# The first mixture-of-experts layer computed sparsely: rows scattered to their two experts by indirect DMA, in chunks of 128 rows and two halves of the batch

## The chip, the core and the metric

The kernel runs on one core of a Trainium2 chip. A core has TensorE (PE, matmuls and transposes into PSUM), VectorE (DVE), ScalarE (ACT), GpSimd (POOL) and SyncE (SP, which here only issues DMAs); they run side by side and meet at semaphores. The metric is the device time of one execution in microseconds, lower is better; each version is executed several times and the median is used.

## What is computed

Two blocks, each a cross-attention and a mixture of 8 experts with the two best experts per token, on x of 16 x 128 rows of 128 numbers. Only the first mixture changes (`xt` is the normalised x, 2048 rows; 8 experts, hidden width 256):

```python
x = x + _L0_xattn_ref(_layernorm(x), ctx_768, Wq, bq, Wk, bk, Wv, bv)
# _L0_ffn_ref:
logits = xt @ Wg
probs = softmax(logits)
topw, topi = top_k(probs, 2)
topw = topw / sum(topw)
combine = sum(one_hot(topi, E) * topw[..., None], axis=1)
h = relu(einsum('nd,edf->enf', xt, W1))
y = einsum('enf,efd->end', h, W2)
out = einsum('ne,end->nd', combine, y)
x = x + out
x = x + _L1_xattn_ref(_layernorm(x), ...)   # 16 heads
x = x + _L1_ffn_ref(_layernorm(x), ...)     # 8 experts, width 512, two best
```

## The kernel before

The 16 samples ("tiles", 128 rows each, `xs[:, t, :]`) are worked in 4 groups of GT = 4 tiles. Every engine has its own program; the order on each is that in which the code is written, and an engine stands still at a semaphore wait with all that is queued behind it.

Stage A is the first attention of a group (`a_project_k`, `a_project_qv`, `a_scores`, `a_transpose`, `a_attend` on PE; `a_norm`, `a_shift`, `a_sum`, `a_add` on DVE). Stage B is the first mixture. `b_logits`, `b_shift` and `b_route` give each row eight weights `w0`, six of them zero. Then all 8 experts run over all rows of the group: `hidden(g, e)` multiplies the transposed rows by `W1` of expert e as three matmuls of split 32-bit parts for each of two halves of the hidden width, 512 columns each (`mm_parts`, line 457); ACT applies relu (line 970); `output(g, e)` multiplies by `W2` in 8 matmuls of 128 columns; DVE adds the weighted result to `xs` (line 1271). The loop body `experts(g, g + 1)` on each engine puts stage A of the next group between the experts of this one. After the last group `first_q` projects the first queries of stage C, and `scores(0, 0, 0)` opens stage C, the second attention, 16 turns of one tile each. Stage D is the second mixture.

The layer norms need a power on POOL (line 356): DVE writes the variance, POOL raises it, DVE scales the rows (line 1167). SP issues all plain DMAs in one row; a load of 64 KB takes the same route as one of 2 MB. `value_load` (line 308) reads a number from SBUF into a register of an engine; before, each engine does this once, near the end of the program.

## Time and profile before

| | |
|---|---|
| median of 3 runs | 453.18 us (451.52 to 453.22) |
| profiled execution, own time | 454.02 us |
| its span, first to last instruction | 452.3 us |
| PE busy | 413.3 us (91%) |
| DVE busy | 318.8 us (70%) |
| ACT busy | 251.4 us (56%) |
| POOL busy | 103.7 us (23%) |
| stage A of group 0 and first keys | 8 to 28 us |
| stage B (with A of groups 1 to 3) | 28 to 162 us |
| stage C | 162 to 378 us |
| stage D | 378 to 452.3 us |

The profile records each instruction with its start and length, what released it when it had waited, each DMA from its issue to its landing, and the clock that TensorE was granted. Busy shares are means over stages that have different limits, so the stage has to be looked at, not the sum.

### The profile page before, as it was taken

The page shows a single profiled execution, that of the slowest core. Times are in us where ns is not written, and L with a number is a line of the kernel's source. Part 1 is how long each engine was busy: PE and PEld are TensorE (multiplying, and loading weights), DVE is VectorE, ACT ScalarE, POOL GpSimd, SP SyncE. Part 2 cuts the span into 40 slices and gives each one's busy share as a digit, 9 for nine tenths or more (in the row PEclk, how much of TensorE's full clock was granted, in tenths as well). Part 3 has the DMA queues.
Part 4 walks back from the last instruction along what each step waited for, and adds up shares of the span by engine and source line. Part 5 has one row for each costly group of instructions (what it writes and reads, how often), then busy time and mean ns, then how long its engine had stood idle before and what let it go on. Part 6 is the DMA issues. An engine that isn't in the chain of part 4 may idle for free.

```text
span 452.3 us, 10093 instructions
## 1 busy us (share of the span) xinstructions
PE 413.3 (91%) x3512; PEld 352.0 (78%) x3512; DVE 318.8 (70%) x941; ACT 251.4 (56%) x705; POOL 103.7 (23%) x185
## 2 busy tenths in 40 slices
PE   2989999999979979999999999999999898977797
PEld 1758998988979968888888888888888775757576
DVE  2355766676666467788888888888887786748664
ACT  1554443443424356688767678777678665840323
POOL 1440010010121541221324332233431126202200
PEclk9989999999989988999999999999999999999999
DMA  6910002700000000000000000000000000000003
GB/s 186 322 48 17 2 1 78 312 0 17 0 0 1 10 1 2 10 1 3 11 1 10 1 6 7 2 2 0 1 3 1 1 2 2 1 1 0 1 2 94
DMA packets 8410, 13.16 MB, mean 29 GB/s; under 512 B 1288, under 2 KB 6768, under 8 KB 7856
## 3 DMA queue, kind: packets, MB, share of 16 engines
q1 hardware_dynamic: 8368, 12.61, 8.5%
q8 instruction: 25, 0.41, 0.4%
q14 instruction: 17, 0.14, 0.1%
HBM read 11.56 MB, written 1.05 MB: 28 GB/s over the span
## 4 chain that ended last, share of the span: by engine, by line
PE 54%; issue 25%; ACT 10%; DVE 8%; POOL 1%; DMA 1%; SPq 1%; POOLq 0%; DVEq 0%; ACTq 0%
PE ps L457 46%; ACT pb L1019 9%; PE ps L605 6%; DVE qk L1439 1%; DVE qk L1356 1%; DMA bv0r<-in_bv 1%; DVE xng L1167 1%; SPq L262 1%; DVE qT L1356 1%; ACT pb L1117 1%; POOL rstd L356 1%; DVE kT L1356 0%; DVE xs L1271 0%; PE ps L852 0%; PE ps L657 0%
## 5 line engine op out<-in xcount | busy, mean ns | idle before, releaser
L356 POOL TENSOR_TENSOR rstd<-var,neghalf 128x4 f32<-128x4 f32 x29 | 29.4, 1015 | 236.8 <-DVE var L1161 236.8
L1019 ACT ACTIVATE pb<-ps,nmax 128x128 f32<-128x128 f32 x256 | 78.8, 396 | 3.1 <-DVE nmax L1324 3.1
L457 PEld LDWEIGHTS ps<-w,hid 128*128 128x128 f32 x512 | 63.2, 195 | 3.3 <-issue 0.7
L457 PE MATMUL ps<-w,hid 128*128 128x128 f32 x512 | 63.8, 279 | 0.5 <-DVE xs L1271 0.5
L970 ACT ACTIVATE hid<-ps 128x512 f32<-128x512 f32 x64 | 37.9, 597 | 42.7 <-PE ps L457 39.9
L1271 DVE SCALAR_TENSOR_TENSOR xs<-ps,w,xs 128x128 f32 (+1 forms) x128 | 36.0, 344 | 28.0 <-PE ps L457 25.8
L1347 DVE TENSOR_TENSOR pb<-pb,psums 128x512 f32<-128x512 f32 x64 | 48.5, 758 | 2.2
L1324 DVE TENSOR_REDUCE nmax<-ps 128x4 f32<-128x512 f32 x64 | 41.2, 686 | 9.9 <-PE ps L457 9.9
L1011 ACT COPY pb<-ps 128x512 f32<-128x512 f32 x48 | 26.8, 590 | 31.1 <-PE ps L605 31.1
L605 PE MATMUL ps<-ident,pb 128*128 128x128 f32 x256 | 36.1, 284 | 0.5 <-DVE pb L1347 0.5
L457 PE MATMUL ps<-pb,v 128*64 128x128 f32 x512 | 35.2, 279 | 1.4 <-DVE pb L1331 1.4
L457 PEld LDWEIGHTS ps<-pb,v 128*64 128x64 f32 x512 | 27.5, 137 | 7.1 <-issue 3.4
L605 PEld LDWEIGHTS ps<-ident,pb 128*128 128x128 f32 x256 | 28.1, 143 | 5.4 <-DVE pb L1347 1.5
L1019 ACT ACTIVATION_READ_ACCUMULATOR pb<-ps,nmax 128x1 f32 x128 | 32.1, 251 | 0.0
L457 PE MATMUL ps<-wo,headsT 128*128 128x128 f32 x256 | 31.3, 275 | 0.7 <-issue 0.7
L457 PEld LDWEIGHTS ps<-wo,headsT 128*128 128x128 f32 x256 | 29.8, 192 | 0.9 <-issue 0.9
L457 PE MATMUL ps<-xTh,w1h 128*128 128x512 f32 x64 | 29.2, 456 | 0.2 <-DVE xTl L1249 0.2
L1336 DVE TENSOR_REDUCE psums<-pb 128x4 f32<-128x512 f32 x32 | 22.0, 686 | 8.0 <-ACT pb L1019 7.5
L1117 ACT COPY pb<-ps 128x1024 bf16<-128x1024 bf16 x8 | 7.6, 1022 | 34.0 <-PE ps L852 34.0
L457 PE MATMUL ps<-xTl,w1h 128*128 128x512 f32 x64 | 26.0, 406 | 0.0
L457 PE MATMUL ps<-xTh,w1l 128*128 128x512 f32 x64 | 25.8, 404 | 0.0
L457 PE MATMUL ps<-qk 64*128 64x128 f32 x256 | 19.5, 293 | 4.6 <-ACT pb L1019 4.6
(239 smaller groups left out, 876.4 us busy)
## 6 DMA issues: line engine op xcount, KB each, us to landing
w<-in_W SPq DMA_DIRECT2D x2, 1024.0 KB, 9.3
ewis<-in_ewi SPq DMA_DIRECT2D x1, 2048.0 KB
ewos<-in_ewo SPq DMA_DIRECT2D x1, 2048.0 KB
xs<-in_x SPq DMA_DIRECT2D x4, 256.0 KB, 11.3
out_x<-xs SPq DMA_DIRECT2D x4, 256.0 KB, 2.9
ctxg<-in_ctxT SPq DMA_DIRECT2D x4, 192.0 KB, 2.9
ctxg<-in_ctxT SPq DMA_DIRECT2D x7, 96.0 KB, 2.1
wq<-in_Wq SPq DMA_DIRECT2D x1, 512.0 KB, 8.9
```

What stands on the lines that cost most here:

```text
L356: pool.tensor_tensor(rstd[:], var[:], neghalf[:], ALU.pow).then_inc(sem("ln_rstd"), 1)
L457: return pe.matmul(dst, lhsT, rhs, start=start, stop=stop)
L605: last = pe.transpose(ps[4 + a][:, h, :], prob[2 * u + a][:, h, :], ident[:])
L970: last = act.activation(hidB[e % 2][f], ps[F0 * (e % 2) + f][:].rearrange("p t n -> p (t n)"), ACT.Relu)
L1011: act.copy(probT[2 * u + a][:], ps[4 + a][:]).then_inc(sem(f"C_pT{u}{a}"), 1)
L1019: last = act.activation(prob[2 * u + a][:, h, :], ps[2 + a][:, h, :], ACT.Exp, bias=nmax[2 * u + a][:, h:h + 1], accum_out=psums[2 * u + a ...
L1117: act.copy(pickT[:, GT * q:GT * (q + 1), :, :], bank).then_inc(sem("E_pickT"), 1)
L1271: last = dve.scalar_tensor_tensor(xt, ps[4 + e % 2][:, t:t + 1, :], tile(GT * g + t, w0)[:, 0, e:e + 1], xt, ALU.mult, ALU.add)
L1324: dve.tensor_reduce(nmax[2 * u + a][:], ps[2 + a][:], AX.X, ALU.max, negate=True)\
L1336: link(dve.tensor_reduce(psums[2 * u][:], prob[2 * u][:], AX.X, ALU.add))
L1347: dve.tensor_tensor(prob[k][:], prob[k][:], stretch(psums[k][:].unsqueeze(2), 2, P), ALU.mult)\
L1356: dve.tensor_scalar((kT, qT)[b % 2][(b // 2 + 1) % 2][:, 6:8, :, :], ps[1][:].rearrange("p (c j) n -> p c j n", j=2), (1.0, DH ** -0.5)[b ...
```

## The change

Stage B computes only the rows that chose an expert. The batch is cut into PARTS = 2 halves (groups 0 and 1, groups 2 and 3). For each half:

- `b_route` keeps which two experts each row chose; `b_rank` on PE counts, with small matmuls, how many rows before it chose the same; `b_slots` on DVE makes from this the row's two places in a buffer `xd` in device memory.
- `scatter(g)` on POOL writes the normalised rows to these places, an indirect DMA of 128 rows for each tile and each of its two choices: 8 for a group, 16 for a half. Each expert's region gets 128 rows of zeros behind its last row, by 8 DMAs whose addresses SP reads into registers.
- `list_chunks` on DVE lists, for CH = 23 chunks of 128 rows, which expert and which place in `xd` each has. 23 is enough for every split of 2048 pairs over 8 experts, and 23 are always run.
- For each chunk: SP loads it from `xd`, PE transposes it, DVE copies the transpose (`copy_xT`) and that expert's `W1` (`copy_w1`), PE does 2 matmuls of 128 columns, ACT applies relu, PE does 2 more, ACT copies the result, and SP stores two chunks at a time to `yd`. Which expert's weights are used comes from a register on DVE and on PE, the place from one on SP; four are read at a time (FETCH). There are NX = 5 load buffers.
- `gather_back(t)` on POOL fetches each row's two results, an indirect DMA for each of the two choices of a tile, and `combine(t)` on DVE adds them with their weights. Tiles 0 to 2 are combined during the chunks of the second half, the others in the turns of stage C (`combine(b + 3)`).

The arithmetic of the experts is plain 32-bit in place of three split products. Stage A of groups 0 and 1 runs first and interleaved, with two sets of PSUM banks; stage A of group 2 and 3 runs ahead of the chunks and, in its later steps, between the chunks of half 0. The whole context is loaded at the start (`ctx_all`), the value bias is added by a matmul, the score shift is folded into the exponential, and `W1` is no longer split.

```diff
+PARTS = 2
+CH = 2 * PT + E8 - 1
+NX = 5
+FETCH = 4
...
+            def load_chunk(a, c):
+
+                i = CH * a + c
+                if c % FETCH == 0:
+                    for k in range(c, min(c + FETCH, CH)):
+                        at[k] = sp.value_load(chunk_r[0:1, a, k:k + 1], min_val=0, max_val=PARTS * ROOM - 1)
+                r = at[c]
+                wait(sp, "X_tr", i - NX + 1)
+                sp.dma_start(xload[i % NX][:], xd[bass.ds(r, 1), :, :].rearrange("a p d -> p (a d)"))\
+                    .then_inc(sem(f"X_in{i % NX}"), 16)
+                sp.free_register(r.val)
+
+            def store_chunks(a, c, n):
+
+                i = (CH + 1) // 2 * a + c // 2
+                sp.wait_ge(sem("X_yout"), CH * a + c + n)
+                sp.dma_start(yd[a][c:c + n, :, :].rearrange("c p d -> p c d"), yc[i % 2][:, 0:n, :])\
+                    .then_inc(sem(f"X_st{i % 2}"), 16)
+
+            for a in range(PARTS):
+                sp.wait_ge(sem("X_tails"), a + 1)
+                ends = [sp.value_load(tails[0:1, a, e:e + 1], min_val=0, max_val=(PARTS * ROOM - 1) * P) for e in range(E8)]
+                for r in ends:
+                    sp.dma_start(xrows[bass.ds(r, P), :], zeros[:]).then_inc(sem("X_tail"), 16)
+                    sp.free_register(r.val)
+                sp.wait_ge(sem("X_chunks"), a + 1)
+                sp.wait_ge(sem("X_tail"), 16 * (PARTS + E8 * (a + 1)))
+                for g in range(PG * a, PG * (a + 1)):
+                    sp.wait_ge(sem(f"X_sc{g}"), 16 * 2 * GT)
+                for c in range(NX - 2):
+                    load_chunk(a, c)
+                for c in range(CH):
+                    if c + NX - 2 < CH:
+                        load_chunk(a, c + NX - 2)
+                    if c % 2 == 1:
+                        store_chunks(a, c - 1, 2)
+                store_chunks(a, CH - 1, 1)
...
+            def scatter(g):
+
+                pool.wait_ge(sem("X_slots"), g + 1)
+                for t in range(GT):
+                    for k in range(2):
+                        pool.indirect_dma_start(xrows, bass.IndirectOffsetOnAxis(ap=slots[:, GT * g + t, k:k + 1], axis=0),
+                                                xnB[g % 2][:, t, :], None).then_inc(sem(f"X_sc{g}"), 16)
...
-            with pe.Fori(0, G - 1) as g:
-                experts(g, g + 1)
+            def chunks(a, between):
+
+                i = CH * a
+                transpose_chunk(i)
+                transpose_chunk(i + 1)
+                pe.wait_ge(sem("X_chunks"), a + 1)
+                hidden_chunk(i)
+                for c in range(CH):
+                    if c + 2 < CH:
+                        transpose_chunk(i + c + 2)
+                    if c + 1 < CH:
+                        hidden_chunk(i + c + 1)
+                    output_chunk(a, c)
+                    for step, n in between.get(c, ()):
+                        step(n)
...
+            def chunks(a, between):
+
+                for c in range(CH):
+                    i, j = CH * a + c, (CH + 1) // 2 * a + c // 2
+                    act.wait_ge(sem("X_h"), i + 1)
+                    wait(act, "X_y", i - 1)
+                    act.activation(hTc[i % 2], ps[i % 2][:, 0:F0, :], ACT.Relu).then_inc(sem("X_relu"), 1)
+                    act.wait_ge(sem("X_y"), i + 1)
+                    if c % 2 == 0:
+                        wait(act, f"X_st{j % 2}", 16 * (j // 2))
+                    act.copy(yc[j % 2][:, c % 2, :], ps[2][:, 0, :]).then_inc(sem("X_yout"), 1)
+                    for step, n in between.get(c, ()):
+                        step(n)
...
-            with dve.Fori(0, G - 1) as g:
-                chain.loop(g, 20)
-                experts(g, g + 1)
+            chunks(0, {-1: [(a_sum, 2), (a_sum, 3)], 1: [(a_add, 2)], 2: [(b_moments, 2), (a_add, 3)], 3: [(b_scale, 2)],
+                       4: [(b_moments, 3)], 5: [(b_scale, 3)], 6: [(b_shift, 2)], 8: [(b_shift, 3)],
+                       9: [(b_route, 2)], 11: [(b_route, 3)], 12: [(b_slots, 2)], 13: [(b_slots, 3)],
+                       14: [(list_chunks, 1)], 16: [(list_returns, 1)]})
```

On SP, before, there is one loop of three context loads inside stage B (the names: `ctxg` is the context of a group, `in_ctxT` its source):

```order
L293 UNCONDITIONAL_BRANCH [waits C_v1]
L293 ISA
L262 ISA [waits A_v]
L262 DMA ctxg<-in_ctxT 96x512
L293 REGISTER_ALU
L293 COMPARE_AND_BRANCH
```

On SP, now, each half has a row of chunk loads (`xload`, from `xd`) and paired stores (`yd`, from `hid1`); here the loads of chunks 4 to 7 of half 0 and the stores of chunks 0 to 3:

```order
L378 DMA xload4<-xd 128x128
L386 DMA yd0<-hid1 128x2x128 [waits X_yout]
L378 ISA [waits X_tr]
L378 DMA xload0<-xd 128x128
L378 ISA [waits X_tr]
L378 DMA xload1<-xd 128x128
L386 DMA yd0<-hid1 128x2x128 [waits X_yout]
L378 ISA [waits X_tr]
L378 DMA xload2<-xd 128x128
```

The load of chunk 5 (`xload0`) now stands behind a store that waits for ACT's copy of chunk 1 (`X_yout`), and the load of chunk 7 (`xload2`) behind the one that waits for chunk 3.

On PE, before, an expert of a group in stage B is two rows of three matmuls and eight output matmuls:

```order
L457 MATMUL ps2<-xTh,w1h 128x512
L457 MATMUL ps2<-xTl,w1h 128x512
L457 MATMUL ps2<-xTh,w1l 128x512
L457 MATMUL ps3<-xTh,w1h 128x512
L457 MATMUL ps3<-xTl,w1h 128x512
L457 MATMUL ps3<-xTh,w1l 128x512
L530 REGISTER_ALU
L457 MATMUL ps4<-w12,hid0 128x128 x8
```

On PE, now, turn 9 of the chunk loop of half 0 and the start of turn 10: the transpose of chunk c + 2, the hidden matmuls of chunk c + 1 (`w1c`), the output matmuls of chunk c (`w12`):

```order
L695 MATMUL ps3<-ident,xload1 128x128 [waits X_xT,X_in1]
L607 MATMUL ps0<-xTc0,w1c0 128x128 [waits X_relu,X_w1,X_xT]
L607 MATMUL ps0<-xTc0,w1c0 128x128
L607 ISA [waits X_yout,X_relu]
L607 MATMUL ps2<-w12,hid0 128x128
L607 ISA
L607 MATMUL ps2<-w12,hid0 128x128
L695 MATMUL ps3<-ident,xload2 128x128 [waits X_xT,X_in2]
L607 MATMUL ps1<-xTc1,w1c1 128x128 [waits X_relu,X_w1,X_xT]
```

The wait for the landed load (`X_in`) of chunk c + 2 now stands ahead of the output matmuls of chunk c. In every fourth turn four register loads (`TENSOR_LOAD topiD`) stand ahead of the output matmuls as well.

On POOL, before, stage B holds a power for each norm and one split of weights:

```order
L368 UNCONDITIONAL_BRANCH
L368 ISA
L356 TENSOR_TENSOR rstd<-var,neghalf 128x4 [waits ln_var]
L368 REGISTER_ALU
L368 COMPARE_AND_BRANCH
L393 CAST wqh<-wq1 128x1024 [waits C_k_first,k_in,c_in]
```

On POOL, now, the indirect DMAs stand between them (`xnB` are the normalised rows, `topiD` holds the places):

```order
L465 TENSOR_TENSOR rstd<-var,neghalf 128x4 [waits ln_var] x4
L486 DMA xd<-xnB0,topiD 20736x128 [waits X_slots]
L486 DMA xd<-xnB0,topiD 20736x128 x7
L486 DMA xd<-xnB1,topiD 20736x128 [waits X_slots]
L486 DMA xd<-xnB1,topiD 20736x128 x7
L465 TENSOR_TENSOR rstd<-var,neghalf 128x4 [waits ln_var] x2
L536 CAST wqh<-wq1 128x1024 [waits C_first,k_in,c_in]
```

All 16 scatters of half 0 stand in a row, and SP's first chunk load waits for the last of them.

## Rows read from the trace of the kernel before

**Rows 1.** Busy time by stage; columns: window, length, PE, PEld, DVE, ACT, POOL busy, PEclk, DMA share, GB/s

```profile
28.00:162.00 134.00, 130.25 (x883) 117.22 (x883) 85.19 (x368) 53.98 (x95) 19.09 (x20) 0.97 0.10 38
162.00:176.00 14.00, 10.49 (x82) 9.19 (x81) 10.23 (x23) 8.15 (x31) 3.76 (x4) 0.76 0.00 1
```

**Rows 2.** Timeline, opening of stage C (start, length, engine, line, operation, count)

```profile
157.09 0.48 PE L457 MATMUL ps<-xT,wqh 128*128 128x256 f32 x2
...
158.08 2.75 ACT L1044 ACTIVATE qk<-ps 128x512 f32<-128x512 f32 x4 [1.90 <-PE ps L457]
...
162.02 1.16 PE L457 MATMUL ps<-qk 64*128 64x128 f32 x16
```

**Rows 3.** The page's costliest groups: count, busy us, mean ns, idle before

```profile
L457 PE MATMUL ps<-w,hid 128*128 128x128 f32 x512 | 63.8, 279 | 0.5 <-DVE xs L1271 0.5
```

**Rows 4.** Timeline from the start: first norm of DVE and a slow small load

```profile
3.82 0.87 DVE L1156 BATCH_NORM_STATS2 stats<-xs 128x6 f32<-128x128 f32 x4 [3.82 <-DMA xs<-in_x]
...
6.10 0.81 SPq L262 DMA_DIRECT2D wg<-in_Wg  x1
6.51 1.11 DVE L1167 TENSOR_SCALAR xng<-xs,mv,rstd 128x128 f32<-128x128 f32 x4 [1.21 <-POOL rstd L356]
```

**Rows 5.** The chain that ended last, the last load stage A waits for

```profile
4.20 3.89 DMA bv0r<-in_bv
```

**Rows 6.** Timeline of POOL: a power, then the constants, first and last

```profile
24.37 1.02 POOL L356 TENSOR_TENSOR rstd<-var,neghalf 128x4 f32<-128x4 f32 x1 [2.10 <-DVE var L1161]
25.35 0.16 POOL L331 IOTA iotab<- 128x32 bf16 x1
...
27.90 0.20 POOL L350 TENSOR_SCALAR_AFFINE_SELECT in_bin<-in_bin 128x16 f32<-128x16 f32 x1
```

**Rows 7.** Timeline: exponentials of one tile each, and the attention's addition

```profile
21.64 1.13 DVE L1225 SCALAR_TENSOR_TENSOR xs<-ps,ssum,xs 128x128 f32<-128x128 f32 x4 [1.81 <-PE ps L457]
...
165.52 1.40 ACT L1019 ACTIVATE pb<-ps,nmax 128x128 f32<-128x128 f32 x5 [3.12 <-DVE nmax L1324]
```

**Rows 8.** Timeline of DVE: the routing of a group, first and last of the steps kept

```profile
35.30 0.36 DVE L1173 MAX8 top<-lg 128x8 f32<-128x8 f32 x4
...
37.27 0.29 DVE L1186 TENSOR_TENSOR rt<-iota,topf 128x32 f32<-128x32 f32 x2
```

**Rows 9.** Instructions of line 308, the register load: ns min/median/max, start

```profile
L308 SPq TENSOR_LOAD <-nchi x1: 465/465/465, 426.2 to 426.2; - x1
L308 SPq FUSED_REGOPS  x1: 179/179/179, 426.7 to 426.7; - x1
```

**Rows 10.** Instructions of line 312, the stores of the output

```profile
L312 SPq DMA_DIRECT2D out_x<-xs x4: 394/410/528, 443.9 to 445.7; - x4
...
DMA to landing us min/median/max: 2.4/2.9/3.3
```

**Rows 11.** The page's DMA issues: a 64 KB load, us to landing

```profile
wq<-in_Wq SPq DMA_DIRECT2D x1, 64.0 KB, 2.2
```

**Rows 12.** Timeline of PE: the same 8 transposes at two granted clocks

```profile
170.21 1.97 PE L605 MATMUL ps<-ident,pb 128*128 128x128 f32 x8
...
244.61 1.09 PE L605 MATMUL ps<-ident,pb 128*128 128x128 f32 x8
```

**Rows 13.** Timeline of ACT and DVE: small copies out of PSUM

```profile
154.25 0.37 ACT L1026 CAST xT<-ps 128x256 fp32r<-128x256 f32 x1 [1.46 <-PE ps L642]
...
162.13 0.27 ACT L1038 CAST xTh<-ps 128x128 fp32r<-128x128 f32 x1 [1.30 <-PE ps L659]
...
164.60 0.28 DVE L1317 TENSOR_TENSOR xTh<-ps,xTh 128x128 fp32r<-128x128 f32 x1
```

**Rows 14.** Timeline of stage C, DVE in a turn, the idle time in brackets

```profile
252.49 0.29 DVE L1369 TENSOR_TENSOR xs<-ps,xs 128x128 f32<-128x128 f32 x1 [0.64 <-PE ps L457]
```

**Rows 15.** Timeline: POOL and DVE side by side

```profile
123.71 3.98 DVE L1167 TENSOR_SCALAR xng<-xs,mv,rstd 128x128 f32 x4 [1.12 <-POOL rstd L356]
...
124.75 2.35 POOL L394 TENSOR_TENSOR wql<-wq,wqh 128x1024 fp32r<-128x1024 f32 x1
```

More of the change, by code:

```diff
@@ L257, in build @@
         CONST2 = 11
+        CONST3 = 6
         @block.sync
@@ L369, in _ @@
+            for n in range(2, G + PG):
+                power(n)
+            for g in range(PG):
+                scatter(g)
+            for n in range(G + PG, 2 * G):
                 power(n)
@@ L732, in project_out @@
                 last.then_inc(sem("C_out"), 1)
-            experts(G - 1)
+            chunks(1, {18: [(first_x, 0)]})
+            first_q()
             for b in range(B):
@@ new lines, in a_copy_v @@
+            def a_copy_v(n):
+                act.wait_ge(sem("A_v"), n + 1)
+                act.copy(valA[n % 2][:], banks_a(n)[1][:]).then_inc(sem("A_v_out"), 1)
+            def a_exp(n):
+                act.wait_ge(sem("A_max"), n + 1)
+                for t in range(GT):
+                    last = act.activation(probA[n % 2][:, t, :], banks_a(n)[0][:, t, :], ACT.Exp,
+                                          bias=nmax[n % 2][:, t:t + 1])
+                last.then_inc(sem("A_exp"), 1)
@@ L973, in experts @@
-            def experts(g, n=None):
-                steps = {1: a_project_k, 2: a_project_q, 3: a_exp, 4: a_copy_pT, 7: b_copy_xT}
-                for e in range(E8):
-                    relu(g, e)
-                    if n is None and e == E8 - 2:
-                        first_x()
-                    if e == 1:
-                        b_exp(g)
-                    if n is not None and e in steps:
-                        steps[e](n)
-            act.wait_ge(sem("a_in"), 16 * 6)
+                act.activation(lg[n % 2][:], shift[n % 2][:], ACT.Exp).then_inc(sem("B_lexp"), 1)
```

611 lines of the change are left out of this document (396 added, 215 removed).

## The prediction

> **What bounds the kernel now.** I read the busy time by stage first. From 28 to 162 us, while the first mixture runs, PE is busy 130 of 134 us at a mean clock of 0.97 [rows 1]: stage B is bound by PE's work and nothing else is near it (DVE 85, ACT 54, POOL 19). So a change of stage B is read from the moment at which stage C opens, 162.0 us [rows 2]. What lies behind is not rewritten, apart from one step of DVE in the turns of stage C. The work does shrink: the output matmuls ran 512 times in 63.8 us, 0.125 us each [rows 3], and now 46 chunks of five such matmuls are 230, some 29 us, in place of 130. The question is whether anything else then fills the time. So the sum is not over removed work but along the new chain, from the first load to stage C.
>
> **Up to the first scatter.** DVE's first step now waits for the small loads of stage A. The last of them landed at 4.20 + 3.89 = 8.1 us [rows 5]; one more stands ahead of it, the 0.8 us issue of `wg` [rows 4]: 9.0. A norm of four tiles takes from 3.82 to 7.62, 3.8 us [rows 4]. Two of them: 16.6. The third waits for its power, which stands on POOL behind the power of the second (ends about 15.5), the constants, 25.35 to 28.10 = 2.8 us [rows 6], and six new ones of like size, about 1.0; with the power's own 1.0 and the scaling's 1.1 it ends at 21.4. Then in DVE's order: a maximum 0.7, the fourth norm 3.8, a maximum 0.7, 26.6. The exponentials of group 1 must be done before ACT copies the transposes of group 0: 5 took 1.40, so four 1.1 [rows 7]; with two 512-column copies of 0.6 and the attention matmuls of 0.7: 29.6. Adding is 1.1 [rows 7] and the norm 3.7: 34.4. Group 1 follows with a sum 0.9, 1.1 and 3.7: 40.1. Shifts, transposes, a copy and logits between them 2.6, the routing 35.30 to 37.56 = 2.3 [rows 8], the slots about 1.0, four small steps like those: **46**.
>
> **The scatter.** No indirect DMA is in the trace. Below stands SP's issue of a plain DMA, 0.41 us [rows 10]; POOL's arithmetic on 128 x 4 numbers takes 1.0 [rows 6], and I see no reason for 128 addresses to be cheaper; above, twice as much, 2.0. I take 1.2, near POOL's own row. Sixteen: 19.2, which hides the second group's routing; landing in device memory 2.9 [rows 10]: 68.1. The zeros of SP (8 register loads, 8 DMAs, from about 50) are done by then. The next four register loads are on the path. One is 0.465 + 0.179 [rows 9], 0.65 us; four are 2.6. A 64 KB load lands 2.2 after its issue [rows 11]: 72.9. Transpose 0.3, copy 0.28 [rows 13], DVE's own four register loads 2.6, the weight copy 0.2: the first hidden matmul runs at **76.3**.
>
> By the Trainium skill, page "DMA: Bandwidth & Descriptors", section "Anatomy of one DMA — SWDGE (gpsimd) path", a DMA generated on POOL costs about 2.0 us fixed plus its bytes, most of it the receipt of the write; no run here shows it yet. As a landing it would take 0.9 from the 2.9 above, as a cost of each DMA one after the other it would add 13.
>
> **The pace of the chunks.** This carries most of the sum. Four things compete. PE's work is 0.63 us a chunk. ACT's round (relu of 128 x 256, 0.37; two output matmuls, 0.4; copy of 128 x 128, 0.27 [rows 13]; handovers) is 1.2. SP's own work, four register loads, four loads and two stores for four chunks, is 2.6 + 2.0 + 0.95, 1.4 a chunk. And there is a closed chain. SP issues the load of chunk c + 4 only behind the store that waits for ACT's copy of chunk c; PE has that chunk's transpose ahead of the output matmuls of chunk c + 2; and the next store waits for that. Once around is two chunks: handover 0.05, store issue 0.45, address and load 0.05 + 2.2 to the landing [rows 10, 11], five matmuls, ACT's copy 0.27, two handovers 0.1. The matmuls: 8 transposes took 1.09 us at full clock and 1.97 where the mean granted clock was 0.76, between its two levels of 1.2 and 2.4 GHz, after PE had idled a quarter of the time [rows 1, 12]. PE will idle more than that here, so 0.24 each, 1.2, and 0.2 to drain. Sum **4.5** for two chunks. In every second round PE makes four register loads ahead of an output: from ACT's copy on, three matmuls less what is already passed 0.2, loads 2.6, output 0.7, copy 0.3, relu 0.4, output 0.7, copy 0.3, less overlap: **5.0**. So 9.5 for four, 2.37 a chunk; 22 steps and 2.0 for filling and draining are **54.1** a half. In half 0 DVE also does stage A and B of groups 2 and 3, some 22 us of steps in 23 turns. It has 0.5 us of chunk work a turn and 2.6 in each fourth, so most fits under the rounds; not the two turns where register loads meet over 2 us of steps (2 and 14, about 3 each) nor the routings (2 in all): 8 more. Bounds of the pace: 2.0, with PE at full clock and register loads that overlap, and 2.8, with DVE's and PE's register loads each adding one.
>
> **Between the halves.** SP starts half 1 only behind the last store of half 0: 0.5; eight register loads 5.2; eight stores of zeros 3.7; their landing 2.9; four register loads 2.6; the load 2.2; then as above 3.4. That is **20.5**, with nothing of the experts running. The scatter of half 1 is then long done: its slots are written in turns 12 and 13, it needs 19.2 + 2.9 = 22 us, and SP asks for it some 36 us later (ten turns, then the 12.3 us of zeros).
>
> **The opening of stage C** was overlapped with the last expert. Now it stands alone: first query matmul 157.09, last eviction 160.83 [rows 2], 3.8, and 0.2: 4.0.
>
> Sum: 76.3 + 54.1 + 8 = 138.4; + 20.5 = 158.9; + 54.1 = 213.0; + 4.0 = 217.0 against 162.0, **55 us later**. In stage C DVE adds `combine`, two additions of 0.34, in 13 turns. It had waited 0.64 just behind that place [rows 14], so nearly all is hidden: 1 us; uncovered it would be 9. POOL's 2 gathers a turn fit, since a turn is 13.5 us. Total + 56: the span 452.3 becomes 508.3. The profiled execution took 454.0, 1.7 more than its span; so 510.0, and the median of the runs lay 0.8 below it: **509 us**.
>
> **Rivals.** (1) Faster: the loads run ahead. If the closed chain does not bind and SP's 1.4 does, with scatters at 0.6 (start 66.7, 9.6 earlier) and a gap of 17: 66.7 + 33 + 17 + 33 + 4 = 153.7, 8 us earlier than 162, 446 us. Between the two, at this start and gap, the change breaks even at a pace of 1.6. For it: PE's work falls by 100 us and five buffers are there. Against it: the order of SP, in which two of the three loads ahead stand behind a store. (2) Scatter and gather are dearer. At 2.0 each the start is 12.8 later; with the pace at 2.8 (18 more) and combine uncovered it is some 545. For it: the trace shows that DVE and POOL hinder each other. A scaling of four tiles took 3.98 us beside POOL's work on 128 x 1024, and 1.11 alone [rows 4, 15]. In half 1's scatter DVE copies weights from SBUF to SBUF each turn. The cover is 36 us less the landing for 16 DMAs, 2.1 us each; from there it reaches the path, and at 3.0 each it adds 15 and gives 524. By the Trainium skill, page "SBUF — State Buffer", section "Who interferes with whom", a DVE copy of 32-bit numbers within SBUF can shut POOL out for its whole length, descriptor writing included; the 3.98 agrees that the two share something, in the other direction. (3) Slower by less: register loads that overlap, PE at full clock, scatter at 0.6: 9.6 + 8 + 8 + 4 earlier, some 480. (4) The change does what it says only in PE's sum: the chunk count is fixed at 46 in any split, so no input makes it shorter.
>
> **Chances.** The main case, 485 to 530: 0.66. Case 3, 474 to 485: 0.09. Case 2, above 530: 0.12, of which 0.05 below 540. Case 1, faster: 0.10; no change: 0.03. Range 474 to 540, which holds 0.80. A measurement of this kernel tells about 0.5% from no change. Faster 0.10, same 0.03, slower 0.87.
>
> **What would show it.** PE's share in the chunk stages falls under 40% and its mean clock well under 0.97; PE's transposes wait for the load of `xload`, and SP for ACT's copy; two chunks take about 4.5 us; the first hidden matmul runs near 76 us; between the halves PE stands for about 20; stage C opens near 217 and takes as long as before. I am wrong if the transposes do not wait for loads, if an indirect DMA costs POOL under 0.6 or over 2, or if stage C grows by more than 5.

## The result: 525.2 us, 16% slower, and the profile after

The changed kernel takes 525.18 us (median of 4 runs, 522.54 to 528.94) against 453.2 before: ratio 1.159, 95% interval 1.151 to 1.168. The profiled execution took 522.54 with a span of 520.7; before 454.02 and 452.3. The forecast was 509, the range 474 to 540, the span 508.3. So direction and range hold, and 16 us are missing: 12.4 in the span, the rest because the median lies 2.6 above the profiled execution instead of 0.8 below. One of the six runs of the experiment static_idx (504.1 us) fell in a slower state of the chip, seen by its lower clock, and is left out of its median.

The stages, from the table of busy time by stretch (columns: window, length, then busy us and count of PE, PEld, DVE, ACT and POOL, granted clock of PE, DMA share, GB/s). It answers to [rows 1]:

```profile
28.00:50.00 22.00, 16.88 (x80) 11.28 (x79) 12.83 (x65) 8.15 (x19) 2.01 (x2) 0.78 0.10 33
50.00:73.00 23.00, 13.14 (x68) 7.67 (x68) 8.88 (x46) 7.16 (x16) 15.82 (x16) 0.72 0.22 69
73.00:81.30 8.30, 0.89 (x2) 0.39 (x3) 0.73 (x4) 0.00 (x0) 0.00 (x0) 0.50 0.14 40
81.30:151.20 69.90, 48.66 (x273) 43.40 (x273) 31.70 (x147) 15.56 (x52) 20.84 (x20) 0.71 0.19 54
151.20:170.00 18.80, 0.93 (x3) 0.41 (x3) 0.85 (x4) 0.00 (x0) 7.60 (x8) 0.55 0.28 77
170.00:232.25 62.25, 41.92 (x211) 37.00 (x212) 16.74 (x63) 13.17 (x47) 16.06 (x17) 0.72 0.18 49
232.25:235.50 3.25, 2.69 (x23) 2.45 (x21) 0.00 (x0) 2.43 (x5) 2.41 (x2) 1.00 0.55 116
```

Where before one row held 134 us with PE busy for 130 [rows 1], there are now an opening until 81.3 us, half 0 (69.9 us from its first hidden matmul to the end of ACT's last copy), a gap of 18.8 in which PE does 3 matmuls, half 1 (62.25), and the first queries. Stage C's first scores run at 235.5, 73.5 us later than before. The clock in the halves is 0.71 and 0.72 where it was 0.97.

PE's busy time has hardly shrunk: the seven rows add to 125.1 us, against 130.3 in the one row before. The chunks make 414 matmul records, 184 of the hidden matmuls, 184 of the output matmuls and 46 transposes, and these are busy for 100.5 us (41.1 + 41.5 + 17.9 in the page's costliest groups). The group of the output matmuls, to be held against [rows 3]:

```profile
L607 PE MATMUL ps<-w,hid 128*128 x184 | 41.5, 364 | 18.5 <-issue 16.5
```

A chunk has two output matmuls in the code, so each is two records here; [rows 3] has 512 records for 256 matmuls as well. Only a transpose is a single record. A chunk is thus nine records, not five.

The opening, from the timelines of DVE and POOL (start, length, engine, line, operation; the idle time before it and who ended it in brackets), to be held against [rows 4, 6, 8]:

```profile
24.56 0.69 DVE L1418 TENSOR_REDUCE nmax<-ps 128x4 f32<-128x512 f32 x1 [4.51 <-PE ps L607]
...
47.57 0.19 DVE L1445 TENSOR_REDUCE smax<-ps 128x4 f32<-128x32 f32 x1 [3.67 <-PE ps L607]
...
51.40 1.23 POOL L486 DMA_INDIRECT xd<-xnB,topiD  x1 [8.97 <-DVE topiD L1473]
70.83 0.96 POOL L486 DMA_INDIRECT xd<-xnB,topiD  x1 [0.31 <-issue]
```

An indirect DMA is 0.96 us of POOL and 0.30 between two, so 16 take 51.4 to 71.8. The landings and the register loads, from the instructions of their lines (ns min/median/max, first and last start), beside [rows 9 to 11]; lines 713 and 1519 are the register loads of PE and DVE, line 375 those of SP:

```profile
L713 PEldq TENSOR_LOAD <-topiD x46: 293/300/573, 81.7 to 227.2; - x46
...
L1519 DVEq TENSOR_LOAD <-topiD x46: 296/303/558, 78.0 to 223.5; - x46
...
L375 SPq TENSOR_LOAD <-rank x46: 260/267/401, 73.1 to 216.3; - x46
...
L486 POOL DMA_INDIRECT xd<-xnB,topiD x32: 954/958/1234, 51.4 to 143.7; - x32
...
DMA to landing us min/median/max: 2.2/2.2/3.1
```

Now the chunks. First the groups of waits of half 1, from 170 to 232 us (who waited for whom: us in total, times, longest us):

```profile
ACT hid L1183 <- PE ps L607: 47.6, 23, 5.7
DVE xTc L1529 <- PE ps L695: 26.5, 17, 3.5
...
PEld ps L607 <- issue: 14.3, 10, 2.9
DVE w1c L1522 <- issue: 11.6, 5, 2.7
PEld ps L695 <- DMA xload<-xd: 11.0, 9, 2.2
```

ACT waits for output matmuls at every copy, and DVE for the transposes (line 695). Those are consequences. The waits that nothing hands on are three: PE's and DVE's "issue", which here are mostly the register loads, and the landing of `xload`. Eight us of the timeline show how they follow each other:

```profile
176.57 0.38 SPq L386 DMA_DIRECT2D yd<-hid  x1
...
177.14 0.88 SPq L378 DMA_DIRECT2D xload<-xd  x2
177.72 0.27 ACT L1183 COPY hid<-ps 128x128 f32<-128x128 f32 x1 [0.89 <-PE ps L607]
...
179.10 0.29 DVE L1522 COPY w1c<-w 128x256 f32 x1 [2.32 <-issue]
179.45 0.33 PE L695 MATMUL ps<-ident,xload 128*128 128x128 f32 x1 [1.76 <-DVE w1c L1522]
...
180.71 0.27 ACT L1183 COPY hid<-ps 128x128 f32<-128x128 f32 x1 [2.44 <-PE ps L607]
...
181.88 3.33 SPq L378 DMA_DIRECT2D xload<-xd  x2
183.54 0.97 PE L607 MATMUL ps<-w,hid 128*128 x4 [2.31 <-issue]
...
184.54 0.27 ACT L1183 COPY hid<-ps 128x128 f32<-128x128 f32 x1 [3.28 <-PE ps L607]
```

DVE stands for four register loads (2.32), PE with it; one turn later PE stands for its own four (2.31); and SP's two loads from 181.88 on take 3.33 together because its four register loads lie between them. From one of ACT's copies to the next there are 2.99 and 3.83 us in these two rounds, 1.96 and 1.67 in the two behind them: 10.4 for four chunks, where the prediction had 9.5.

SP's queue between the halves:

```profile
145.47 6.06 SPq L386 DMA_DIRECT2D yd<-hid  x3
156.09 3.97 SPq L393 DMA_DIRECT2D xd<-zeros  x8
164.07 4.67 SPq L378 DMA_DIRECT2D xload<-xd  x5
```

After the last store at 151.5 come eight register loads until 156.1, the zeros until 160.1, their landing and four register loads until 164.1; PE's first transpose had then waited 15.04 us. Stage C itself is no longer. Its 64 row maxima, first and last start (164.8 and 369.8 before):

```profile
L1614 DVE TENSOR_REDUCE nmax<-ps x64: 678/686/692, 236.7 to 439.9; 128x4 f32<-128x512 f32 x64
```

### The profile page after: what moved, and what is told of

The parts are those of the page before. It is cut to its first block, busy times and chain, and to the rows that moved or that the text cites. A ratio compares the mean times of both kernels' runs of the same rounds, so it can differ in the third digit from the quotient of the medians.

```text
span 520.7 us, 10339 instructions
## 1 busy us (share of the span) xinstructions
PE 402.1 (77%) x3270; PEld 330.7 (64%) x3270; DVE 309.4 (59%) x934; ACT 239.4 (46%) x743; POOL 163.8 (31%) x253
## 3 DMA queue, kind: packets, MB, share of 16 engines
q0 software_dynamic: 2048, 4.20, 2.8%
## 4 chain that ended last, share of the span: by engine, by line
PE 52%; DVE 12%; issue 11%; ACT 11%; DMA 5%; POOL 4%; SPq 3%; DVEq 3%; ACTq 0%; POOLq 0%
PE ps L607 43%; ACT pb L1244 7%; PE ps L805 5%; DMA xload<-xd 4%; POOL xd L486 3%; DVEq L1519 2%; PE ps L695 2%; POOL rstd L465 1%; DVE qk L1731 1%; DVE stats L1381 1%; DVE xs L1429 1%; DVE qk L1646 1%; SPq L322 1%; SPq L375 1%; SPq L391 1%
## 5 line engine op out<-in xcount | busy, mean ns | idle before, releaser
L1529 DVE COPY xTc<-ps 128x128 f32<-128x128 f32 x46 | 13.3, 289 | 74.1 <-PE ps L695 74.0
L1183 ACT COPY hid<-ps 128x128 f32<-128x128 f32 x46 | 12.2, 265 | 95.6 <-PE ps L607 95.6
L607 PE MATMUL ps<-w,hid 128*128 x184 | 41.5, 364 | 18.5 <-issue 16.5
L695 PE MATMUL ps<-ident,xload 128*128 128x128 f32 x46 | 17.9, 388 | 45.8 <-DMA xload<-xd 37.9
L607 PE MATMUL ps<-xTc,w1c 128*128 128x128 f32 x184 | 41.1, 365 | 9.6 <-issue 4.4
L607 PEld LDWEIGHTS ps<-w,hid 128*128 128x128 f32 x184 | 33.6, 257 | 23.1 <-issue 22.9
L486 POOL DMA_INDIRECT xd<-xnB,topiD x32 | 31.3, 977 | 38.4 <-DVE topiD L1473 29.3
L607 PEld LDWEIGHTS ps<-xTc,w1c 128*128 128x128 f32 x184 | 35.8, 272 | 11.7 <-issue 11.3
L1179 ACT ACTIVATE hid<-ps 128x256 f32<-128x256 f32 x46 | 17.9, 389 | 34.9 <-PE ps L607 34.7
L1522 DVE COPY w1c<-w 128x256 f32 x46 | 14.9, 323 | 27.4 <-issue 27.4
```

What stands on the lines that cost most here:

```text
L486: pool.indirect_dma_start(xrows, bass.IndirectOffsetOnAxis(ap=slots[:, GT * g + t, k:k + 1], axis=0), xnB[g % 2][:, t, :], None).then_inc( ...
L607: return pe.matmul(dst, lhsT, rhs, start=start, stop=stop)
L695: pe.transpose(ps[3][:, 0, :], xload[i % NX][:], ident[:]).then_inc(sem("X_tr"), 1)
L1179: act.activation(hTc[i % 2], ps[i % 2][:, 0:F0, :], ACT.Relu).then_inc(sem("X_relu"), 1)
L1522: dve.tensor_copy(w1c[i % 2][:].unsqueeze(1), w1[:, bass.ds(e, 1), :, :]).then_inc(sem("X_w1"), 1)
L1529: dve.tensor_copy(xTc[i % 2][:], ps[3][:, 0, :]).then_inc(sem("X_xT"), 1)
```

## The experiments

The theories. **A**, the prediction's: the closed chain (SP issues a load only behind the store that waits for ACT) sets the pace, and PE's register loads lengthen every second round a little. **B**: the register loads of PE and of DVE lie in different turns, each adds its whole 2.3 us, and the chain matters little. Both were put to the same four kernels. For every run the halves are read as above: from the first hidden matmul to the end of ACT's last copy.

The gap is the time from the end of half 0 to the first hidden matmul of half 1. The kernel before was measured again beside each group of runs (medians 452.4 to 453.7), and the ratio is to that.

| run | first hidden matmul | half 0 | gap | half 1 | first maximum of C | median, ratio to before (95%) |
|---|---|---|---|---|---|---|
| changed kernel | 81.3 | 69.9 | 18.8 | 62.3 | 236.7 | 525.2, 1.159 (1.151 to 1.168) |
| static_idx | 79.6 | 57.3 | 16.1 | 54.9 | 213.5 | 497.9, 1.097 (1.092 to 1.102) |
| static_sp | 80.0 | 68.8 | 16.8 | 61.3 | 231.4 | 519.5, 1.144 (1.139 to 1.150) |
| store_lag | 81.1 | 68.1 | 18.8 | 56.7 | 229.2 | 518.7, 1.146 (1.141 to 1.151) |
| fetch1 | 78.8 | 59.9 | 15.3 | 61.1 | 220.5 | 509.5, 1.123 (1.118 to 1.129) |
| fetch1_lag | 78.3 | 55.4 | 15.2 | 47.7 | 202.1 | 489.7, 1.081 (1.078 to 1.085) |
| static_all_lag | 75.9 | 49.9 | 14.3 | 39.8 | 184.4 | 474.0, 1.048 (1.042 to 1.055) |
| fetch1_lag_relu | 78.1 | 54.3 | 15.4 | 47.2 | 200.9 | 492.0, 1.087 (1.082 to 1.091) |
| fetch1_lag_relu_hoist | 78.6 | 54.9 | 7.2 | 46.7 | 192.7 | 481.8, 1.063 (1.060 to 1.067) |
| scatter_twice | 101.5 | 69.9 | 23.4 | 62.3 | 261.6 | 553.5, 1.225 (1.218 to 1.232) |
| no_back | 82.1 | 70.8 | 18.5 | 61.3 | 237.2 | 524.8, 1.159 (1.152 to 1.165) |
| splits_gap | 77.8 | 54.9 | 15.3 | 44.9 | 199.4 | 487.2, 1.077 (1.070 to 1.085) |
| floor | 77.1 | 47.8 | 10.2 | 39.0 | 179.1 | 469.1, 1.038 (1.032 to 1.044) |

**static_idx.** No register loads on PE and DVE. The experts are fixed, so the rows meet other experts than they chose.

```diff
-                if c % FETCH == 0:
-                    for k in range(c, min(c + FETCH, CH)):
-                        of_chunk[k] = pe.value_load(chunk_e[0:1, a, k:k + 1], min_val=0, max_val=E8 - 1)
-                e = of_chunk[c]
+                e = c % E8
...
-                    last = mm(ps[2][:, 0, :], hTc[i % 2][:, f, :], w2[:, bass.ds(e, 1), f, :],
+                    last = mm(ps[2][:, 0, :], hTc[i % 2][:, f, :], w2[:, e:e + 1, f, :],
```

(and the same in DVE's `copy_w1`)

> PE and DVE take the expert of chunk c as the fixed number c % 8 and make no register loads; SP keeps its own. The rows then meet the wrong experts. Half 1 of the changed kernel took 62.3 us from its first hidden matmul to ACT's last copy, 2.62 a chunk; half 0 69.9. Theory A (the prediction's): the closed chain over SP's store and load sets the pace, so every round becomes 4.5 for two chunks: 2.25 a chunk, half 1 near 54, half 0 near 60, the whole some 18 us shorter (507). Theory B: the four register loads of PE and the four of DVE, 2.3 us each, lie in different turns and each adds by itself: up to 4.6 of 10.5 us per four chunks go, 1.5 to 1.7 a chunk, half 1 near 40, the whole 40 to 50 shorter (480).

Half 1 54.9, as theory A wrote; half 0 57.3; the whole 27 shorter, between the two (18 and 40 to 50). What ended PE's waits changed altogether. The groups of waits over the whole span of this kernel:

```profile
PEld ps L695 <- DMA xload<-xd: 44.4, 25, 15.7
```

The timeline of its half 1 shows the closed chain bare, by SP's stores and loads and the transposes behind them:

```profile
162.58 0.38 SPq L386 DMA_DIRECT2D yd<-hid  x1
...
163.46 3.08 SPq L378 DMA_DIRECT2D xload<-xd  x2
165.54 0.36 PE L695 MATMUL ps<-ident,xload 128*128 128x128 f32 x1 [1.93 <-DMA xload<-xd]
...
167.95 0.38 SPq L386 DMA_DIRECT2D yd<-hid  x1
...
168.52 0.85 SPq L378 DMA_DIRECT2D xload<-xd  x2
...
170.79 0.33 PE L695 MATMUL ps<-ident,xload 128*128 128x128 f32 x1 [0.97 <-DMA xload<-xd]
...
172.34 0.38 SPq L386 DMA_DIRECT2D yd<-hid  x1
```

From store to store it is 5.37 us and then 4.39. SP's register loads lie between the two loads of the first of these rounds (3.08 for two), but behind the load that the transpose at 165.54 waited for, so they are not on the way to the store at 167.95. What differs is PE. From the transpose that waited to the next store it is 2.41 us in the first round and 1.55 in the second, 0.86 of the 0.98. The table of busy time shows nine records of PE in 2.08 us, at little more than the lower clock:

```profile
165.50:168.00 2.50, 2.08 (x9) 1.79 (x9) 0.49 (x2) 0.34 (x2) 0.00 (x0) 0.54 0.09 26
```

In the second round (170.8 to 172.1) the granted clock was 1.00. SP's register loads hold back the second load, and with it a transpose: 0.53 at 168.15 and 0.73 two stores later. So the closed chain is there, and its length depends on the clock. The register loads are there too, and in the changed kernel each hides part of the other.

**static_sp.** The same on SP alone: the chunks are loaded from fixed places, which hold other rows.

```diff
-                if c % FETCH == 0:
-                    for k in range(c, min(c + FETCH, CH)):
-                        at[k] = sp.value_load(chunk_r[0:1, a, k:k + 1], min_val=0, max_val=PARTS * ROOM - 1)
-                r = at[c]
+                r = ROOM * a + REGION * (c % E8) + c // E8 % 2
```

> Only SP's register loads for the chunks go: it loads fixed places that hold other rows. Theory A: SP's 2.3 us per four chunks lie within the wait for ACT's copy, so nothing but the fill of each half changes: 2 us each, the whole 4 shorter (521). Theory B: SP's loads for the next chunks stand behind its own four register loads in every second round, which makes that round's transpose late by up to 1.8: 5 rounds a half, 6 to 9 a half, the whole 15 shorter (510).

5.6 less, the halves 1.1 and 1.0 less each, the gap 2.0, the start 1.3. While PE and DVE stand for their own loads, most of SP's are hidden. Theory A's number, within 2.

**store_lag.** Stores two turns later.

```diff
-                    if c % 2 == 1:
-                        store_chunks(a, c - 1, 2)
+                    if c % 2 == 1 and c > 1:
+                        store_chunks(a, c - 3, 2)
+                store_chunks(a, CH - 3, 2)
                 store_chunks(a, CH - 1, 1)
```

> SP stores a pair of chunks two turns later, so that no load stands behind the wait for ACT's newest copy; register loads stay. Theory A: the closed chain is gone, the rounds without register loads of PE fall from 4.5 to some 3.2, the whole 12 to 15 shorter (511). Theory B: most rounds end on register loads, so only a few us go (520 to 523).

6.5 less, between the two (12 to 15, and a few us). Half 1 fell by 5.6, half 0, which is full of DVE's steps, by 1.8.

**fetch1.** `FETCH = 4` becomes `FETCH = 1`.

> FETCH 4 becomes 1: each engine makes one register load a turn in place of four in each fourth turn; as many loads in all. Theory A: the round is the closed chain with one register load of PE in it, 0.58 more a chunk, less what hides under the wait for the load: 2.2 to 2.6 a chunk, no change to 15 us shorter. Theory B: PE's, DVE's and SP's single loads now run side by side in the same turn and partly under waits; a chunk costs 1.5 + 0.6 = 2.1, the whole some 25 us shorter (500). If a register load first drains its engine's queue, a single one in each turn costs more than a quarter of four and the time rises.

16 less, where theory A left room for none to 15 and theory B wrote 25. Half 0 fell by 10.0 and half 1 by 1.2: in half 1 the rounds that lost the bursts went over to the chain. PE's transposes now waited 43.6 us for `xload` in 19 places, against 37.9 in 13 of the changed kernel. The start came 2.5 earlier, the gap shrank by 3.5, since SP, PE and DVE fetch one number ahead of their first chunk, not four. Each theory is right in some of the four and wrong in others. What fits all of them is two causes of like size, each hidden by the other; then both taken away must give more than their sum.

**fetch1_lag.** Both edits.

> One register load a turn and the later stores together. Alone the first gave -16 us and left half 1 at 61.1, the second gave -6.5 and left it at 56.7. If the closed load-store chain and the register loads each hide behind the other (theory AB), both together give more than the sum: half 1 falls to some 46 (2.0 a chunk), half 0 to 53, the whole to about 490. If the two gains only add (theory S): 503.

35.5 us less than the changed kernel, where the parts add to 22.2. Half 1 47.7, expected 46. More than the sum, as two causes that hide each other must give. Its rounds run at 1.44 to 1.95 us for the first thirteen chunks of half 1. What is left stands in the last nine rounds (1.7 to 4.3 us each). Part of that is in this piece of its timeline:

```profile
180.17 1.85 DVE L1523 COPY w1c<-w 128x256 f32 x1 [0.57 <-issue]
...
180.82 1.04 POOL L537 CAST wkh<-wk 96x1024 fp32r<-96x1024 f32 x1
...
181.94 2.34 POOL L538 TENSOR_TENSOR wkl<-wk,wkh 96x1024 fp32r<-96x1024 f32 x1
...
182.14 2.29 DVE L1523 COPY w1c<-w 128x256 f32 x1
```

The copy of w1 from SBUF to SBUF takes 0.29 alone, and where they overlap it ends within 0.2 us of the end of POOL's cast or subtraction: 1.85 and 2.29.

**static_all_lag.** static_idx, static_sp and store_lag in one.

> No register load in the chunk loops on any engine, fixed places and experts (other rows meet other experts), and the later stores: what is left is the engines' own round. Theory AB: ACT's relu, PE's output, ACT's copy in a row: 1.45 us a chunk at half clock, the shortest round in the trace of the changed kernel, or 1.2 with PE at full clock; half 1 about 36 with its filling, half 0 about 43, the whole near 465. If the round were set by the landing of loads (1.9 each, three ahead), half 1 would stay above 45 and the transposes would still wait for xload in most turns.

474.0, 9 above the 465 expected: half 1 39.8 and half 0 49.9, not 36 and 43. The bare round is 1.35 and holds for most of the first twelve rounds of half 1; the later ones, beside DVE's steps for stage C, take up to 3.2. So the engines' own row sets the bare round, and the landing of the loads does not. Which engine's row it is, the run floor shows below.

**fetch1_lag_relu.** ACT's relu one chunk ahead of its copy.

```diff
+                relu(CH * a)
                 for c in range(CH):
                     i, j = CH * a + c, (CH + 1) // 2 * a + c // 2
-                    act.wait_ge(sem("X_h"), i + 1)
-                    wait(act, "X_y", i - 1)
-                    act.activation(hTc[i % 2], ps[i % 2][:, 0:F0, :], ACT.Relu).then_inc(sem("X_relu"), 1)
+                    if c + 1 < CH:
+                        relu(i + 1)
                     act.wait_ge(sem("X_y"), i + 1)
```

> As fetch1_lag, and ACT makes the relu of chunk c + 1 ahead of the copy of chunk c, so that it runs beside the output matmuls of chunk c. If ACT's row of relu, output, copy bounds the short rounds: 0.2 to 0.4 less a chunk, 8 to 15 us in all against fetch1_lag. If PE's or DVE's register load ends the wait in most rounds: under 4 us.

The halves lose 1.6 together, and the median is 2.3 higher, not lower. That is what the second alternative says: a register load ends the wait in most rounds. The rise lies behind stage C, where this run took 84.1 us and fetch1_lag 80.8, and has another cause, told below.

**fetch1_lag_relu_hoist.** Half 1's zero tails, one in each of half 0's last eight turns.

```diff
                     if c % 2 == 1 and c > 1:
                         store_chunks(a, c - 3, 2)
+                    if a == 0 and c >= CH - 8:
+                        if c == CH - 8:
+                            sp.wait_ge(sem("X_tails"), 2)
+                        zero_tail(1, c - CH + 8)
```

> As fetch1_lag_relu, and SP writes half 1's eight zero tails in the last eight turns of half 0, one a turn, and asks for half 1's first loads ahead of the last store. The gap between the halves was 18.8, of it register loads for the tails 4.4, the zeros' issues and landing 5.5, four register loads 2.3. If SP's row is all of the gap: 18.8 becomes about 5, the whole 10 to 12 us shorter than fetch1_lag_relu. If the scatter of half 1 (16 indirect DMAs of 1.26 us, from the slots of turns 12 and 13 on) lands later than the shorter half 0 ends, it takes SP's place: only 3 to 6 us shorter.

10.2 less, the gap 15.4 to 7.2: SP's row was 8.2 of the gap. The rest lies in stage C and behind it. This is the fastest of the runs that compute everything, and 6.3% slower than the kernel before.

**scatter_twice.** Every scatter issued a second time, into a spare place.

```diff
-                        pool.indirect_dma_start(xrows, bass.IndirectOffsetOnAxis(ap=slots[:, GT * g + t, k:k + 1], axis=0),
-                                                xnB[g % 2][:, t, :], None).then_inc(sem(f"X_sc{g}"), 16)
+                        for rows in (xrows, spare_rows):
+                            pool.indirect_dma_start(rows, bass.IndirectOffsetOnAxis(ap=slots[:, GT * g + t, k:k + 1], axis=0),
+                                                    xnB[g % 2][:, t, :], None).then_inc(sem(f"X_sc{g}"), 16)
```

> The changed kernel, but every scatter is issued twice, the second into a spare place in device memory. In the changed kernel 16 of them took from 51.4 to 71.8, 1.27 us each, and half 1's were landed at 147 while SP asked for them at about 163. If POOL's issue is the price and nothing else: the first hidden matmul comes 20.3 later (101.6); in half 1 20.3 more against a cover of some 16: the gap grows by about 4; the whole 24 longer, 549. If DVE's copies within SBUF and POOL's descriptors hinder each other in the turns of half 0, the half grows by more than 3 (69.9 before) and the whole passes 553. If the landing were the limit (64 KB rows queueing), the first load would come more than 23 later.

The first hidden matmul at 101.5 (expected 101.6), half 0 and half 1 to a tenth as in the changed kernel, the gap 4.6 longer. So the price is POOL's issue alone, 1.27 us each: the 16 of half 0 lie wholly on the path, those of half 1 have a cover of 20.2 - 4.6, some 16 us, and the second set beside DVE's copies hinders no chunk. Of the 28.3 us, 24.9 are this; the rest is again behind the halves. The total passed 553, which the expectation had named as the sign of DVE and POOL hindering each other; but its first sign, a longer half 0, did not come.

**no_back.** No gathers and no additions of the first mixture.

```diff
-                wait(pool, "C_back", t - GT + 1)
-                for k in range(2):
-                    pool.indirect_dma_start(gathered[t % GT][:, k, :], None, yd[a].rearrange("c p d -> (c p) d"),
...
-                for k in range(2):
-                    last = dve.scalar_tensor_tensor(xt, gathered[b % GT][:, k:k + 1, :], w0[:, b, k:k + 1], xt, ALU.mult, ALU.add)
```

> The changed kernel without the 32 gathers and without the two additions a tile: the first mixture isn't added, so later rows differ. The prediction took all but 1 us of combine in stage C as hidden (9 if uncovered) and the gathers as fitting. If so: from the first maximum of stage C to the last, 203.2 us in the changed kernel, stays within 1.5; of half 1 up to 2 go, since three combines stand in its turns; the whole 1 to 4 shorter (521 to 524). If combine or the gathers are on the path of the turns: 7 to 10 us shorter in stage C alone (515).

From the first maximum of stage C to the last 203.2 us, the same as with them; half 1 loses 1.0, half 0 is 0.9 longer; the first maximum of stage C comes 0.5 later. The granted clock of stage C was 1.00 in both, so the two can be compared: the way back is free in stage C. The total is the same (524.8), since the last stage took 84.1 us in place of 80.8.

**splits_gap.** On fetch1_lag, POOL splits wk1 and wv1 right behind half 1's scatter.

```diff
             for g in range(PG, G):
                 scatter(g)
+            split_weights(wk1[:], wkh[:], wkl[:], "C_w")
+            split_weights(wv1[:], wvh[:], wvl[:], "C_w")
```

> As fetch1_lag (489.7 us; half 1 47.7), and POOL splits wk1 and wv1 right behind the scatter of half 1, where no chunk runs, not in the last turns of half 1. There DVE's copy of w1 took 1.85 and 2.29 us beside POOL's cast and subtraction, 0.29 alone. If that hindrance costs what the two rows show: half 1 3 to 4 us shorter, the whole 486. If DVE's norms in turns 12, 14 and 19 (a wait for POOL's power in each) set these turns anyway: under 1.5 shorter.

Half 1 2.8 less, the median 2.5 less with intervals that overlap. No copy of w1 now takes more than 0.55. The two rows held back 3.6 us, so most of it was probably on the path.

**floor.** static_all_lag with all the other edits.

> Everything found so far taken away at once: fixed experts and places in the chunk loops (no register loads, other rows meet other experts), later stores, the relu ahead of the copy, half 1's zero tails in half 0's turns, POOL's splits between the halves. If the costs add as found (static_all_lag 474.0; tails 10 less; splits 3, relu 1 to 2 less): 459, still above the kernel before at 453.4, because some 47 us of row lists and scatter stand ahead of the first chunk. If the prediction's break-even (1.6 us a chunk at its start and gap) holds and the mean pace of both halves comes under 1.6: at or under 453.

469.1, ten above the sum. One term that failed is the gap: 10.2, not 5; against static_all_lag it shrank by 4.1 and not by 10. The timeline of POOL, and of SP and PE, in this kernel:

```profile
110.13 1.05 POOL L499 DMA_INDIRECT xd<-xnB,topiD  x1 [13.81 <-DVE topiD L1486]
...
129.19 0.96 POOL L499 DMA_INDIRECT xd<-xnB,topiD  x1 [0.30 <-issue]
```

```profile
125.04 0.43 SPq L382 DMA_DIRECT2D yd<-hid  x1
...
131.56 1.29 SPq L375 DMA_DIRECT2D xload<-xd  x3
...
133.33 0.47 PE L707 MATMUL ps<-ident,xload 128*128 128x128 f32 x1 [9.57 <-DMA xload<-xd]
```

SP had nothing left to do from 125.5 on and waited for the last scatter, issued at 129.2. The slots come from DVE in turns 12 and 13, and from there 16 scatters take 20 us; what was left of half 0 at that point, 14.8 us, is shorter than that. And the copy of w1 still took 2.14 us once, since POOL's splits had moved into half 1's first turns. With a pace of 1.56 in half 1 but 2.02 in half 0, it is not faster than before.

This kernel also shows whose row that is. With ACT's relu taken ahead the bare round is 1.13, where it was 1.35. The table of busy time for four us of it:

```profile
143.00:147.00 4.00, 4.00 (x33) 3.67 (x33) 1.50 (x6) 2.34 (x8) 3.08 (x4) 1.00 0.62 153
```

PE is never idle there. Nine records at 0.125 us, the price in [rows 3], are 1.13. So at full clock PE's own work is the last floor. At the lower clock nine records took 2.08 in static_idx, and rounds of 1.95 or 1.96 stand in the changed kernel too.

## Why the prediction was right, and where it was not

**The bound and the sign.** The sign is right, and so are the parts named: scatter on the path, closed chain, register loads, gap, stage C standing alone. Case 1 (loads run ahead, 446) fell: with stores out of the way and no register load anywhere it is 474.

**PE's work: 0.63 us a chunk was 1.13 at full clock and about 2 at the lower one.** The step that failed is the reading of [rows 3]. It divides 63.8 us by 512 records and takes the 0.125 as the price of a matmul, but those are 256 matmuls. So the forecast of 230 matmuls and 29 us was 414 records, 52 us at full clock by the same price, and 100.5 as they ran. "PE's work falls by 100 us" fell with it. The break-even pace of 1.6 lies between PE's 1.13 and its 2: while PE ran at the lower clock, no order of the loads could have reached it.

**Up to the first scatter: 46 was 51.4.** The step that failed is the count of DVE's steps as a row without waits for PE. At 24.56 DVE had waited 4.51 for the scores of group 0, and at 47.57 3.67 for the logits of group 1. PE's clock was 0.78 there, and its queue held projections and the first values ahead of what DVE needed.

**The scatter.** 1.2 us each was 1.26, with a longer first one: 20.4 for 19.2. Landing 2.9 was 2.2, counted from the start of the issue, so that SP went on 1.3 after the row's end, at 73.1. From there to the first hidden matmul it was 8.2, as written. So 76.3 became 81.3: 5.4 + 1.2 for the row of scatters, less 1.6 for the landing. The Trainium skill, page "DMA: Bandwidth & Descriptors", section "Anatomy of one DMA — SWDGE (gpsimd) path", puts about 2.0 us fixed on each: as a landing, the 2.2 agrees; as a row of costs one behind the other it does not, since 16 were issued 1.26 apart.

**The pace: 2.37 was 2.62 in half 1.** The sum missed 8.2 us in half 1, and 7.8 in half 0 (62.1 was 69.9, of it 7.6 more than half 1, so the 8 for DVE's steps stood). Of the 8.2, 5.5 are the pace in 22 rounds and 2.6 are filling and draining, 2.0 in the sum and 4.6 here. PE's four register loads stand ahead of the first output, and static_idx, without PE's and DVE's, took 1.2 less.

In the pace the step that failed was "every second round 5.0". It put DVE's four register loads into the cover of PE's. They lie in the turn before, on the engine that PE waits for, and add their own 2.3: the pairs of rounds with register loads took 6.8, 7.1 and 6.5 in the first twelve, not 5.0. The other pairs were shorter than the chain's 4.5, 3.4 to 3.6, because, as I read it, the loads issued in the long rounds were already there. The prediction's upper bound, 2.8, named just this ("with DVE's and PE's register loads each adding one"); the value was taken too near the lower end.

That the pace came within a tenth is partly luck. Two errors go against each other in these terms: the 5.0 is too short, and the 4.5 is too long for pairs that do not wait for a load. The 4.5 itself holds two more. Its "five matmuls, 1.2" are nine records, 2.08 at the lower clock and about 1.2 at full. The round of 4.39 in static_idx agrees with it only because PE's clock was higher there than assumed; at the lower clock the round was 5.37. How much of the pace of the changed kernel is the low clock by itself stays open: no run holds the clock and changes nothing else.

**The marks.** "PE's share under 40%" was wrong: it was 67% and 70% (41.92 of 62.25 us, 48.66 of 69.9), since a chunk is nine records and not five, and since a record is longer at a clock of 0.71. PE is not the bound of most rounds of the changed kernel, as its waits show, but the margin is small: its busy time is 1.8 us of a round of 2.6. The clock itself fell as said. "Two chunks about 4.5" held as a mean of 5.2 only.

**The gap and the opening of C.** 20.5 was 18.8. SP's eight register loads took 4.6 instead of 5.2, and the zeros' landing with the next four 4.0 instead of 5.5; the rest cancels. The opening of stage C, 4.0, was 3.25.

**Stage C and behind: +1 was -5.1** (290.3 from the first scores to the end before, 285.2 after). No part of the change pays for that. combine and the gathers cost nothing (no_back), nearer to the 1 than to the 9. The pieces of the 5.1 are: 1.6 us from the first scores to the first maximum (2.8 before, where DVE first made a constant of the next stage in 1.51; 1.2 after); 1.8 between the first and last maximum (205.0 and 203.2); 1.7 from the last maximum to the end (82.5 and 80.8). The last two are the clock, as the lengths below show for fourteen profiles. The table of busy time for the 8 us after the first maximum, before, and then after:

```profile
164.80:172.80 8.00, 5.55 (x34) 5.18 (x35) 5.43 (x13) 4.68 (x17) 0.51 (x1) 0.63 0.00 0
```

```profile
236.70:244.70 8.00, 6.07 (x62) 5.43 (x63) 6.80 (x15) 6.30 (x25) 0.63 (x1) 1.00 1.00 430
```

**DVE and POOL.** Rival 2 held that the scatter of half 1 would suffer from DVE's copies. It didn't: the scatters kept 0.96 us, and scatter_twice left both halves as they were. The hindrance goes the other way, as in [rows 15]: POOL's arithmetic holds up DVE's copy of w1. By the Trainium skill, page "SBUF — State Buffer", section "Who interferes with whom", the two share ports that one instruction holds for its whole length; the copies of 1.85 and 2.29 us, which end with POOL's instructions, agree. That a copy shuts out the writing of descriptors no run here shows: the indirect DMAs beside the copies took their 0.96 us.

## What to carry to other kernels

Before a price is taken from a group of the profile, count how many records one instruction of the code leaves: here a 32-bit matmul left two, and PE's work was taken at little over half. Where several waits are of like size, cost each round by all engines' stalls in the order of turns, not by the longest: a burst of register loads on the engine that is waited for is not covered by the same burst one turn later on the engine that waits. Take two such causes away together before either is called small; here 16 and 6.5 us became 35.5. And the data that decide the addresses (routing, lists, scatter) stand ahead of all sparse work: here the first chunk ran at 76 to 82 us in every version but scatter_twice (101.5), where the dense form was at work from 28, and with all of the found waits gone that was still not made up.

## What the runs showed of the hardware

- **Four numbers fetched at once cost as much per number as one.** PE's burst of four is 2.31 us, 0.58 each; DVE's 2.32. Singly they stood 0.5 to 0.7 on DVE, and part of that lay under other waits. Bursts only concentrate the stall.
- **A 32-bit matmul of 128 columns is two records of 0.125 us at full clock, a transpose of as many columns one.** Nine such records fill a round of 1.13 us (floor), and took 2.08 at a granted clock of 0.54 (static_idx).
- **A stretch with the same work has several lengths by the clock.** From stage C's last maximum to the end it took about 80.8, 82.4 or 84.1 us in the fourteen profiles of this document. The busy time in two windows from 20 us behind the last maximum on shows what differs, first in the changed kernel, then in scatter_twice:

```profile
459.90:479.90 20.00, 16.91 (x110) 12.46 (x108) 13.73 (x47) 9.95 (x17) 2.89 (x5) 1.00 0.00 1
479.90:499.90 20.00, 14.58 (x152) 10.97 (x153) 13.77 (x53) 4.83 (x6) 3.60 (x11) 1.00 0.00 1
```

```profile
486.10:506.10 20.00, 16.98 (x94) 12.75 (x93) 13.70 (x46) 9.96 (x17) 2.90 (x5) 0.91 0.00 1
506.10:526.10 20.00, 14.51 (x136) 12.91 (x134) 13.38 (x52) 3.67 (x4) 1.83 (x6) 0.91 0.00 1
```

  No stretch at a lower clock, one, or two: each costs 1.65 us. Which of them a kernel gets is not settled here; that it depends on when the stretch begins would fit, and was not tried. It is why a total can differ by 3 us from what the halves say (fetch1_lag_relu).
- **Indirect DMAs of 128 rows of 512 bytes** keep an even beat on POOL, at the median 0.96 us and 0.30 between, also beside DVE's copies; landing takes 2.2 for scatters and 2.6 for gathers.
